# Negating the first terms on GpSimd ahead of the accumulating transfers, and moving the sums in DRAM, in a two-layer fp32 encoder and decoder built from seven-product block multiplications

**Profile.** How to read it: one execution, slowest core, us unless ns; L and a number is a source line. 1 busy time by engine, 2 the same in 40 slices (tenths; PEclk the granted TensorE clock), 3 DMA queues, 4 the chain that set the end, 5 groups by cost and what they waited for, 6 DMA issues and landing times.

```text
span 2270.6 us, 23155 instructions
## 1 busy us (share of the span) xinstructions
PE 2162.0 (95%) x9408; PEld 1781.2 (78%) x9408; DVE 1775.5 (78%) x1336; ACT 1141.1 (50%) x1125; POOL 172.1 (8%) x216
## 2 busy tenths in 40 slices
PE   8997999999999999999999799986999989999997
PEld 6885888777888888888888688865888867888885
DVE  7767889767878998898679589856777859888983
ACT  4463444555755544356656445643544444444542
POOL 0010001110000000000001000010000010001110
PEclk9998999999999999999999899998999999999998
DMA  9999488997938757986876975998976399588986
GB/s 351 299 313 295 130 238 249 307 312 243 290 142 283 233 168 250 273 286 207 254 268 197 322 201 171 292 281 233 303 204 185 111 314 284 153 231 219 231 189 121
DMA packets 72138, 546.80 MB, mean 241 GB/s; under 512 B 8608, under 2 KB 8608, under 8 KB 8608
## 3 DMA queue, kind: packets, MB, share of 16 engines
q0 software_dynamic: 30528, 222.31, 44.6%
q1 hardware_dynamic: 41216, 322.98, 36.1%
q10 hardware_dynamic: 288, 0.02, 0.0%
HBM read 406.87 MB, written 188.74 MB: 262 GB/s over the span
## 4 chain that ended last, share of the span: by engine, by line
PE 69%; DMA 17%; issue 6%; DVE 5%; ACT 1%; POOL 1%; SPq 0%; POOLq 0%; DVEq 0%; ACTq 0%
PE ps L712 23%; PE ps L713 23%; PE ps L714 23%; DMA w_raw<-w_pre 4%; DMA a_raw<-f_sum 4%; DMA a_raw<-xT 2%; DMA x_sum<-a_raw 2%; DMA a_raw<-f_raw 2%; DMA w_raw<-w_enc 2%; DVE w_lo L611 1%; DVE a_lo L603 1%; DMA a_raw<-x_sum 1%; DMA f_sum<-a_raw 1%; DVE quarter L680 1%; DVE a_raw L632 0%
## 5 line engine op out<-in xcount | busy, mean ns | idle before, releaser
L712 PE MATMUL ps<-a_hi,w_hi 128*128 128x512 f32 x3136 | 1232.4, 393 | 92.2 <-DVE w_lo L611 48.8
L713 PE MATMUL ps<-a_lo,w_hi 128*128 128x512 f32 x3136 | 1229.2, 392 | 0.0
L714 PE MATMUL ps<-a_hi,w_lo 128*128 128x512 f32 x3136 | 1228.4, 392 | 0.0
L545 ACT ACTIVATE a_hi<-a_raw 128x1024 fp32r<-128x1024 f32 x392 | 414.9, 1058 | 775.2 <-PE ps L714 721.0
L712 PEld LDWEIGHTS ps<-a_hi,w_hi 128*128 128x128 f32 x3136 | 594.6, 190 | 224.0 <-issue 100.4
L603 DVE TENSOR_TENSOR a_lo<-a_raw,a_hi 128x1024 fp32r<-128x1024 f32 x392 | 478.2, 1220 | 325.9 <-ACT a_hi L545 325.9
L714 PEld LDWEIGHTS ps<-a_hi,w_lo 128*128 128x128 f32 x3136 | 594.2, 189 | 125.1
L713 PEld LDWEIGHTS ps<-a_lo,w_hi 128*128 128x128 f32 x3136 | 594.6, 190 | 123.4
L548 ACT ACTIVATE w_hi<-w_raw 128x1024 fp32r<-128x1024 f32 x392 | 410.6, 1047 | 226.8 <-DMA w_raw<-w_pre 72.4
L611 DVE TENSOR_TENSOR w_lo<-w_raw,w_hi 128x1024 fp32r<-128x1024 f32 x392 | 477.8, 1219 | 30.8 <-ACT w_hi L548 30.8
L680 DVE TENSOR_TENSOR quarter<-ps,quarter 128x1024 f32<-128x1024 f32 x328 | 390.4, 1218 | 46.1 <-PE ps L714 46.1
(11 more groups left out here) (24 smaller groups left out, 272.5 us busy)
## 6 DMA issues: line engine op xcount, KB each, us to landing
w_raw<-w_enc SPq DMA_DIRECT2D x48, 1024.0 KB, 15.5
w_raw<-w_dec SPq DMA_DIRECT2D x48, 1024.0 KB, 14.2
a_raw<-f_raw SPq DMA_DIRECT2D x40, 1024.0 KB, 8.8
a_raw<-xT SPq DMA_DIRECT2D x32, 1024.0 KB, 11.8
f_raw<-quarter SPq DMA_DIRECT2D x32, 1024.0 KB, 12.3
x_hat<-quarter POOLq DMA_DIRECT2D x32, 1024.0 KB, 15.0
a_raw<-x_sum SPq DMA_DIRECT2D x24, 1024.0 KB, 11.5
w_raw<-w_enc POOLq DMA_DIRECT2D x24, 1024.0 KB, 13.4
```

The lines of the kernel that those rows point to most:

```text
L545: act.activation(a_hi[:, r, :], slot(0, u, A_OF[pos])[:, cols], ACT.Copy).then_inc(a_hi_made, 1)
L712: pe.matmul(bank, w_hi[:, r, w], a_hi[:, r, x], start=start, stop=False, skip_group_check=True)
L713: pe.matmul(bank, w_hi[:, r, w], a_lo[:, r, x], start=False, stop=False, skip_group_check=True)
L714: last = pe.matmul(bank, w_lo[:, r, w], a_hi[:, r, x], start=False, stop=stop, skip_group_check=True)
```

**Old kernel.**

- time, median of 3 runs: 2273.38 us (2272.49 to 2273.53)
- the profiled execution's own time, and its span: 2272.44 us, 2270.6 us
- mean granted TensorE clock: 0.978 of full speed
- busy: TensorE, VectorE, ScalarE, GpSimd: 2162.0, 1775.5, 1141.1, 172.1 us
- matmuls: 9408
- TensorE idle before its matmuls: 92.2 us, 48.8 of it until a w_lo of VectorE
- matmuls in 160 to 230 us, 400 to 600 us, 1700 to 1900 us: 223, 814, 814
- chain that ended last: TensorE 69%, DMA 17%, issue 6%, VectorE 5%, ScalarE 1%, GpSimd 1%
- w_dec block into w_raw, issue to landing: median 14.2 us
- w_pre accumulated onto w_raw, issue to landing: median 19.0 us

**Computes.**

```python
B, L, D, F = (1024, 2, 1024, 4096)      # the inputs here have 2048 rows
f = jax.nn.relu(jnp.einsum('bld,ldf->bf', x, W_enc) + b_enc)
x_hat = jnp.einsum('bf,lfd->bld', f, W_dec) + b_dec
```

**Change tried.** ScalarE's negations are gone; GpSimd negates the first term in place with a tensor_scalar, waits for itself, and issues the accumulating transfer. GpSimd's list has the additions of terms one position earlier, and the kept stores of position 4 at 3, of the block 21 at 5 in place of 6; those of 12 and 22 stay at 6. The copies and additions that make x_sum's S1, f_sum's S1 and w_pre in DRAM are at other steps: before, both sides of a pass were made in four successive steps (1 to 4, 28 to 31, 77 to 80, 126 to 129), now each side of each pass has its own first step and the blocks stand one or three steps apart.

```diff
--- before.py
+++ after.py
@@ -145,14 +145,6 @@
 
 
 FIRST, TERMS_BEFORE, TERMS, KEPT, KEPT_BEFORE = counts()
-
-NEG_AT = {(0, "11"): (-1, 2), (1, "11"): (-1, 2), (1, "12"): (-1, 2), (0, "21"): (-1, 4),
-          (0, "12"): (-1, 5), (1, "22"): (-1, 5), (0, "22"): (-1, 6), (1, "21"): (-1, 6)}
-NEG_ORDER = sorted(((u + NEG_AT[side, b][0]) * POSITIONS + NEG_AT[side, b][1], list(NEG_AT).index((side, b)), u, side, b)
-                   for u in range(OUTERS) for side, b in NEG_AT if recipe(u, side)[1][1])
-NEG_COUNT = {(u, side, b): i + 1 for i, (_, _, u, side, b) in enumerate(NEG_ORDER)}
-
-
 def evac_counts():
 
     act = dve = 0
@@ -218,8 +210,13 @@
 FINISH_ORDER = [job for step in sorted(OUTPUT_AT) for job in OUTPUT_AT[step] if job[1] == FINISH]
 FINISHED = {(u, b, s): (i + 1) * NT for i, (u, how, b, c, s) in enumerate(FINISH_ORDER)}
 
+PRE_STEPS = {(0, 0): (1, 1), (1, 0): (1, 1), (1, 1): (7 * POSITIONS + 1, 1), (0, 2): (9 * POSITIONS, 3),
+             (1, 2): (9 * POSITIONS + 1, 3), (1, 3): (11 * POSITIONS, 3), (0, 3): (16 * POSITIONS, 3)}
 PRE_PASSES = [[0, 2, 3], [0, 1, 2, 3]]
-PRE_STEP = [1] + [((p - 1) * len(OUTER) + O4) * POSITIONS for p in range(1, len(PASSES))]
+PRE_AT = {}
+for (side, p), (first, apart) in PRE_STEPS.items():
+    for i, b in enumerate(A_BLOCKS):
+        PRE_AT.setdefault(first + i * apart, []).append((p, side, b))
 STEPS = PRODUCTS + 12
 
 
@@ -262,7 +259,7 @@
         pre_copied = [{b: sem(f"pre_copied{side}_{b}") for b in AT} for side in range(2)]
         pre_added = [{b: sem(f"pre_added{side}_{b}") for b in AT} for side in range(2)]
         biases_loaded = sem("biases_loaded")
-        negated = sem("negated")
+        negated = [[sem(f"a_negated{i}") for i in range(A_SLOTS)], [sem(f"w_negated{i}") for i in range(W_SLOTS)]]
         a_summed = sem("a_summed")
         w_summed = sem("w_summed")
         a_hi_made = sem("a_hi_made")
@@ -387,10 +384,9 @@
                 sp.dma_start(to, part(b, s)).then_inc(stored[b][s], 16)
 
             def copy_pre(p, side, b):
-                if p in PRE_PASSES[side]:
-                    to, terms = pre_terms(p, side, b)
-                    wait_source(sp, p * len(OUTER), side, terms[0], b)
-                    sp.dma_start(to, source(p * len(OUTER), side, terms[0], b)).then_inc(pre_copied[side][b], 16)
+                to, terms = pre_terms(p, side, b)
+                wait_source(sp, p * len(OUTER), side, terms[0], b)
+                sp.dma_start(to, source(p * len(OUTER), side, terms[0], b)).then_inc(pre_copied[side][b], 16)
 
             for side, b in ((0, "11"), (1, "11"), (0, "12"), (1, "21"), (0, "21"), (1, "12"), (1, "22"), (0, "22")):
                 load(0, side, b)
@@ -420,17 +416,16 @@
                 for job in OUTPUT_AT.get(step - 1, []):
                     if job[1] != ONTO:
                         store(*job)
-                for p in range(len(PASSES)):
-                    if 0 <= step - PRE_STEP[p] < 4:
-                        b = A_BLOCKS[step - PRE_STEP[p]]
-                        copy_pre(p, 0, b)
-                        copy_pre(p, 1, b)
+                for p, side, b in PRE_AT.get(step, []):
+                    copy_pre(p, side, b)
             for b in range(2):
                 for s in SUBS:
                     wait_stored(sp, b, s, STORED[OUTERS - 1, b, s])
 
         @block.gpsimd
         def _(pool):
+            negations = [[0] * A_SLOTS, [0] * W_SLOTS]
+
             def add_term(u, side, b):
 
                 if u >= OUTERS or not recipe(u, side)[1][2]:
@@ -438,10 +433,11 @@
                 _, (_, negate, (term,)) = recipe(u, side)
                 s = SLOT[side][u][b]
                 wait_source(pool, u, side, term, b)
+                pool.wait_ge(loaded[side][s], FIRST[side, u, b])
                 if negate:
-                    pool.wait_ge(negated, NEG_COUNT[u, side, b])
-                else:
-                    pool.wait_ge(loaded[side][s], FIRST[side, u, b])
+                    pool.tensor_scalar(raw[side][:, s, :], raw[side][:, s, :], -1.0, None, ALU.mult).then_inc(negated[side][s], 1)
+                    negations[side][s] += 1
+                    pool.wait_ge(negated[side][s], negations[side][s])
                 pool.dma_start(raw[side][:, s, :], source(u, side, term, b), accum_op=ALU.add).then_inc(term_added[side][s], 16)
 
             def keep(u, side, b):
@@ -472,40 +468,38 @@
                 pool.dma_start(result(u, c, s), part(b, s), accum_op=ALU.add).then_inc(final_stored[b][s], 16)
 
             def add_pre(p, side, b):
-                if p in PRE_PASSES[side]:
-                    to, terms = pre_terms(p, side, b)
-                    wait_source(pool, p * len(OUTER), side, terms[1], b)
-                    pool.wait_ge(pre_copied[side][b], 16 * (PRE_PASSES[side].index(p) + 1))
-                    pool.dma_start(to, source(p * len(OUTER), side, terms[1], b), accum_op=ALU.add, max_dma_last_dim=4 * COLS).then_inc(pre_added[side][b], 16)
+                to, terms = pre_terms(p, side, b)
+                more = source(p * len(OUTER), side, terms[1], b)
+                wait_source(pool, p * len(OUTER), side, terms[1], b)
+                pool.wait_ge(pre_copied[side][b], 16 * (PRE_PASSES[side].index(p) + 1))
+                pool.dma_start(to, more, accum_op=ALU.add, max_dma_last_dim=4 * COLS).then_inc(pre_added[side][b], 16)
 
             for step in range(STEPS):
                 u, pos = divmod(step, POSITIONS)
                 v = u + 1
-                for p in range(len(PASSES)):
-                    if 0 <= step - PRE_STEP[p] - 2 < 4:
-                        b = A_BLOCKS[step - PRE_STEP[p] - 2]
-                        add_pre(p, 0, b)
-                        add_pre(p, 1, b)
+                for p, side, b in PRE_AT.get(step - 2, []):
+                    add_pre(p, side, b)
                 q = step - 1
                 w, sub = q // POSITIONS, SUB_OF[q % POSITIONS]
                 if 0 <= q < PRODUCTS and LAST_PART[sub] == q % POSITIONS and what(w)[0][0] == "enc" and w % len(OUTER) == O7:
                     add_buffers(w, sub)
-                if pos == 2:
+                if pos == 1:
                     add_term(v, 0, "11")
                     add_term(v, 1, "11")
                     add_term(v, 1, "12")
-                if pos == 4:
+                if pos == 3:
                     keep(v, 0, "11")
                     keep(v, 1, "11")
                     keep(v, 1, "12")
                     add_term(v, 0, "21")
-                if pos == 5:
+                if pos == 4:
                     add_term(v, 0, "12")
                     add_term(v, 1, "22")
-                if pos == 6:
+                if pos == 5:
                     keep(v, 0, "21")
                     add_term(v, 0, "22")
                     add_term(v, 1, "21")
+                if pos == 6:
                     keep(v, 0, "12")
                     keep(v, 1, "22")
                 if pos == 0 and u > 0:
@@ -571,10 +565,6 @@
                     else:
                         act.activation(tile, tile, ACT.Identity, bias=b_dec_cols[:, at:at + 1]).then_inc(finished, 1)
 
-            def negate(u, side, b):
-                act.wait_ge(loaded[side][SLOT[side][u][b]], FIRST[side, u, b])
-                act.activation(slot(side, u, b), slot(side, u, b), ACT.Copy, scale=-1.0).then_inc(negated, 1)
-
             act.dma_start(b_enc_cols[:, :], b_enc[:, :]).then_inc(biases_loaded, 16)
             act.dma_start(b_dec_cols[:, :], b_dec[:, :]).then_inc(biases_loaded, 16)
             for step in range(STEPS):
@@ -588,9 +578,6 @@
                 for job in OUTPUT_AT.get(step, []):
                     if job[1] == FINISH:
                         finish(*job)
-                for at, _, u, side, b in NEG_ORDER:
-                    if at == step:
-                        negate(u, side, b)
 
         @block.vector
         def _(dve):
```

**After the run.** Slower: a run takes 1.9% more time than it did.

The change made the kernel slower: 2311.5 us (median of 4 runs, 2305.75 to 2337.44) against 2272.9 us (median of 4), a ratio of 1.019 with a 95% interval of 1.011 to 1.027. The profiled execution took 2315.9 us, its span is 2314.0 us, and its mean granted clock is 0.978, the same as before.

The account below looks back on a forecast made before the run. TensorE was taken to bound the kernel where it is fed. 2273 us, less 36 for earlier negations, less 25 for the moved sums in DRAM, plus 25 for VectorE held up, gave 2237 us, range 2195 to 2285.

Parts of the forecast that it names:

- the charge of 25 us: VectorE held up by GpSimd's negations in the six outer products with eight, costing TensorE a few us each: 25 us lost.
- The negation's own duration: One negation on GpSimd, priced by no row: bounded between VectorE's 2.29 us for this size and twice that.
- The wait for ScalarE: GpSimd waits for ScalarE's negation, behind its own copies; on GpSimd it can start some 15 us earlier: 36 us gained.
- the four stalls that it put down to this wait: Four TensorE stalls where GpSimd waited for ScalarE's negation, 72 us together, half of it counted as gain.
- The moved sums: Two stalls with loads of 35 us beside full DMA queues, where f_sum's sums in DRAM ran: 25 of 34 us gained.
- The exclusion: Rival: GpSimd's negations and VectorE's two-input work exclude each other, 100 times 3 to 4.6 us; about 2300 us; one in five.

**Why the prediction was wrong.**

The prediction was 2237 us: 36 us gained because a negation on GpSimd can start as soon as its block is there, 25 us gained by the sums in DRAM moved away from a crowded stretch, and 25 us lost to VectorE. The kernel took 2311.5 us, so the sign was wrong.

- **The main cause.** While GpSimd's negation, which reads and writes SBUF, is at work, VectorE's instructions with two SBUF operands wait, and the other way round. With the negations left out the kernel took 2184.5 us; with memsets in their place, which keep GpSimd nearly as long (5.6 us a term, against 6.3 on average) and only write, 2185.2 us; with the negations, 2311.5 us. The difference of 127 us is thus not GpSimd's time but what the negation does to VectorE. It is 121 us by the fastest of the four runs of the kernel after. The Trainium skill, "SBUF — State Buffer", section "Who interferes with whom", says that VectorE with two SBUF inputs contends with a GpSimd instruction that reads SBUF, not with one that only writes it. Both halves agree with what was measured here: beside the negations VectorE's low parts took 1.46 and 1.49 us, beside the memsets 1.22. A GpSimd instruction that reads and doesn't write was not run.
- **The step that failed: the charge of 25 us.** The prediction took VectorE to have about 13 us of slack in each outer product and 26 us of extra work in the six with eight negations. Its own figures leave 13 us in each of the six, 78 us in all, which would have given 2290 us; it charged 25 with no reason for the smaller figure. To the thirteen outer products with four negations it charged nothing. Measured against the kernel without negations, from the first low part of A in one outer product to that in the next, those with eight took 13.6 us longer on average and those with four 5.8 us longer, on 21 and 10 us of lengthened instructions. (The second and third outer products are left out of this: a stall at the start took up in one what the other lost.) The nine without negations took at most 0.7 us longer.
- **What the slack took up.** In all VectorE was busy 261 us more (2034.3 us against 1773.5 without negations), 2.6 us for each of the 100. Its idle time shrank from 408 us to 280, so 128 us of that was absorbed, and the other 133 us is the difference of the two spans, 2314.0 and 2181.5 us. So about half of the lengthening reached TensorE, and with four negations, too, where 10 us was less than the whole slack. To set the extra work against an outer product's whole idle time was thus too kind. How the slack lies within one wasn't measured; a likely reason, not tested, is that VectorE's low parts feed a ring of only three tiles, so that a pause where VectorE also makes the sums of blocks is not made good by idle time later on.
- **The negation's own duration was bounded too low,** 2.3 to 4.6 us from VectorE's time for this size. Its median is 5.8 to 5.9 us, its best 5.4 and its worst 10.6. As far as it only occupies GpSimd, that costs almost nothing: the memsets cost 0.8 us.
- **The wait for ScalarE was read rightly and priced too low.** A load issued at 1179.07 us landed 4.7 us later and then waited for ScalarE, whose negation of it began at 1210.1 us; without a negation the accumulating transfer followed its load's issue by 5 us, against 33 us before. The prediction took the median landing of 14.2 us and so counted on a start some 15 us earlier. Of the four stalls that it put down to this wait, three went entirely without negations (707 matmuls in place of 623 in 1140 to 1300 us, 884 in place of 814 in both 400 to 600 and 1700 to 1900 us); the one of 160 to 230 us stayed (230 in place of 223), so that one isn't cured by taking the negation away. (Of the stall of 400 to 600 us the new schedule alone had given back a third, 837 matmuls.) Taking the negation from ScalarE's list without putting it anywhere else gained 57 us (2241.6 to 2184.5 us, both with the new schedule), where 36 had been counted. VectorE's waits before its first sum of A's blocks, 62.1 us before and 55.3 of them for kept stores, were 12.9 us without negations. The change removes the same wait, and what it put in its place cost more.
- **The moved sums were priced nearly right:** 29 us with only the new schedule, the negations staying on ScalarE (2271.0 to 2241.6 us), against 25 counted, and 531 matmuls in 1480 to 1600 us in place of 382. The new order of GpSimd's list is in these 29 us too.
- **The exclusion was named as a rival, but at one in five and 2300 us.** It was the main cause. That 2300 us lay 11 us from the time is luck in part: with gains of 61 us kept it leaves 88 us for the exclusion, where 127 us were measured, and the 300 to 460 us that the rival let reach TensorE's operands (100 times 3 to 4.6 us) fit neither. The gains were also larger, 86 us.

Put together: 2271 us, less 29 us for the schedule, less 57 us for ScalarE's late negations, plus 127 us for the exclusion, is 2312 us. This closes by construction, as each term is the difference of two of the measured times; what it gives is the size of each.

**What to carry to other kernels.**

Before work goes to an engine that looks idle (GpSimd 8% busy here), ask what the engine reads while it works: on GpSimd an elementwise pass over SBUF was paid by VectorE at 2.6 us for each 128x2048 block, about half of it in the kernel's time, while pure writes of nearly the same total duration cost 0.8 us in all. A wait in an in-order list (here a block ready some 26 us before ScalarE's list came to it) is worth removing. Two better ways to try than an engine that shares a path with the busiest one are an earlier place for it in the same engine's list, which no run here tried, and not having the operation at all, which was worth 57 us. Don't price such a move by the average slack of a stage: stretches whose slack covered the extra work on average still lost 5.8 us each. And where your own figures leave a remainder, carry it into the sum.

**What the runs showed of the hardware.**

- GpSimd's tensor_scalar over 128x2048 float32 in place took 5.4 us at best and 5.8 us in the median, its memset of the same block 1.8 us; ScalarE's copy with a scale took 1.90 us.
- The exclusion works in both directions. Each of the 100 negations lengthened exactly one VectorE instruction, more than half of them by 3.2 to 3.5 us and none by more than 3.8. The Trainium skill, "SBUF — State Buffer", section "SBUF: two separate sides", has the loser blocked for the winner's full instruction. The measurement differs: a w_lo that started 0.07 us behind a negation of 5.7 us took 5.0 us in place of 1.2 and ended 0.64 us before the negation did. All 82 lengthened low parts ended 0.64 to 0.67 us before their negation, and a low part takes 1.22 us, so by an estimate from these records the last 1.9 us of a negation did not hold VectorE up. Spans recorded on GpSimd are rough.
- GpSimd can be the one that waits, also when it began first. Three of VectorE's eight sums of blocks per outer product (L621, L635 and L640 of the kernel after) kept their 2.28 us, with 2.29 us as their longest, while the other five reached 5.6 to 5.7 us. They did meet negations: ten of them began 2 to 3 us into one, and these ten negations took 9.7 to 10.6 us, the only ones above 9 us. The delay then fell on a later VectorE instruction. With only the negations moved and the old schedule kept the same three sums kept their time as well. Why VectorE keeps its turn there and loses it elsewhere stays open.
